# Adjacency product with residual and layer norm: the weight moved behind the product, two groups started together, rings of 6, 3 and 3, loops written out

**Trace summary.** How to read it: one execution, slowest core, us unless ns; L and a number is a source line. 1 busy time by engine, 2 the same in 40 slices (tenths; PEclk the granted TensorE clock), 3 DMA queues, 4 the chain that set the end, 5 groups by cost and what they waited for, 6 DMA issues and landing times.

```text
span 787.3 us, 9414 instructions
## 1 busy us (share of the span) xinstructions
PE 744.0 (95%) x3136; PEld 572.2 (73%) x3136; DVE 670.2 (85%) x640; ACT 519.4 (66%) x354; POOL 40.8 (5%) x20
## 2 busy tenths in 40 slices
PE   4889999999999999999999999999999999999996
PEld 3556777777887777777777877777777777777784
DVE  5998978989897897978879897897978878888996
ACT  5666666666766666666666666766666666666884
POOL 4663000000000000000000000000000000000000
PEclk9999999999999999999999999999999999999999
DMA  8999999999999999999999999999999999999993
GB/s 341 343 326 348 347 375 349 349 381 352 411 371 349 372 340 377 349 362 343 351 363 359 364 349 364 359 355 362 351 378 350 332 376 339 375 345 338 368 383 131
DMA packets 48824, 277.08 MB, mean 352 GB/s; under 512 B 5424, under 2 KB 5936, under 8 KB 18096
## 3 DMA queue, kind: packets, MB, share of 16 engines
q1 hardware_dynamic: 48816, 276.98, 94.8%
HBM read 272.76 MB, written 4.19 MB: 352 GB/s over the span
## 4 chain that ended last, share of the span: by engine, by line
DMA 43%; DVE 28%; ACT 12%; issue 9%; PE 6%; SPq 1%; DVEq 0%; ACTq 0%
DMA raw<-adj_l 43%; DVE a_lo L236 22%; ACT a_hi L188 12%; PE sums L343 2%; DVE h_full L297 2%; PE sums L337 2%; PE sums L339 2%; DVE z L243 1%; DVE stats L253 1%; DVE stats L247 0%; SPq L139 0%; DVE gap L257 0%; DVE o_sb L288 0%; DVE gap L262 0%; DVE newton L278 0%
## 5 line engine op out<-in xcount | busy, mean ns | idle before, releaser
L236 DVE TENSOR_TENSOR a_lo<-raw,a_hi 128x2048 fp32r<-128x2048 f32 (+1 forms) x304 | 588.0, 1954 | 98.8 <-ACT a_hi L188 96.7
L188 ACT ACTIVATE a_hi<-raw 128x2048 fp32r<-128x2048 f32 (+1 forms) x304 | 499.1, 1647 | 209.8 <-DMA raw<-adj_l 192.7
L337 PE MATMUL sums<-a_hi,h_hi 128*128 128x512 f32 x1024 | 405.7, 396 | 13.7 <-ACT a_hi L188 13.4
L339 PE MATMUL sums<-a_hi,h_lo 128*128 128x512 f32 x1024 | 400.3, 391 | 0.0
L343 PE MATMUL sums<-a_lo,h_hi 128*128 128x512 f32 x1024 | 295.3, 402 | 22.0 <-DVE a_lo L236 21.1
L343 PEld LDWEIGHTS sums<-a_lo,h_hi 128*128 128x128 f32 x1024 | 183.3, 188 | 97.5 <-DVE a_lo L236 64.2
L337 PEld LDWEIGHTS sums<-a_hi,h_hi 128*128 128x128 f32 x1024 | 192.7, 188 | 67.9 <-ACT a_hi L188 11.5
L339 PEld LDWEIGHTS sums<-a_hi,h_lo 128*128 128x128 f32 x1024 | 192.9, 188 | 39.6
L225 POOL TENSOR_TENSOR h_lo<-h_full,h_hi 128x512 fp32r<-128x512 f32 x16 | 40.6, 2538 | 26.9 <-ACT h_hi L203 26.9
L297 DVE TENSOR_TENSOR h_full<-x_sb,w_sb 128x512 f32<-128x512 f32 x16 | 26.2, 1639 | 8.0 <-DMA ident_sb<-ident_l 5.5
L203 ACT ACTIVATE h_hi<-h_full 128x512 fp32r<-128x512 f32 x16 | 10.1, 631 | 23.9 <-DVE h_full L297 23.9
(11 more groups left out here) (14 smaller groups left out, 22.6 us busy)
## 6 DMA issues: line engine op xcount, KB each, us to landing
raw<-adj_l SPq DMA_DIRECT2D x240, 1024.0 KB, 7.1
raw<-adj_l SPq DMA_DIRECT2D x64, 256.0 KB, 6.9
x_sb<-x_l SPq DMA_DIRECT2D x16, 256.0 KB, 4.7
out_l<-o_sb SPq DMA_DIRECT2D x15, 256.0 KB, 7.6
out_l<-o_sb SPq DMA_DIRECT2D x2, 128.0 KB, 1.7
w_sb<-w_l SPq DMA_DIRECT2D x1, 64.0 KB, 3.1
ident_sb<-ident_l SPq DMA_DIRECT2D x1, 64.0 KB, 3.8
```

The source lines that it names most:

```text
L188: act.activation(a_hi[:, slot, chunks], raw[:, slot, chunks], ACT.Copy).then_inc(hi_made, 1)
L236: vec.tensor_tensor(a_lo[:, slot, chunks], raw[:, slot, chunks], a_hi[:, slot, chunks].bitcast(F32), ALU.subtract).then_inc(lo_made, 1)
L337: pe.matmul(sums[:, bank], h_hi[:, k * CHUNKS + c], a_hi[:, slot, c], start=(k == 0 and c == 0), stop=False)
L339: pe.matmul(sums[:, bank], h_lo[:, k * CHUNKS + c], a_hi[:, slot, c], start=False, stop=False)
```

**Timings so far.**

| what | value |
|---|---|
| time, median of 3 runs | 789.64 us (787.66 to 790.35) |
| the profiled execution, span | 787.3 us |
| PE (matmul) busy | 744.0 us, 95% |
| DVE (VectorE) busy | 670.2 us, 85% |
| ACT (ScalarE) busy | 519.4 us, 66% |
| POOL (GpSimd) busy | 40.8 us, 5% |
| DMA | 277.08 MB, mean 352 GB/s over the span |
| share of the DMA engines' time taken by packets | 94.8% |
| chain that ended last | DMA 43%, DVE 28%, ACT 12%, issue 9%, PE 6% |

**Reference program.**

```python
# x (8192, 128) f32, adj (8192, 8192) f32 (about 0.1% of it non-zero, stored dense), W (128,)
hidden = x * W                      # W scales the columns of x
y = x + adj @ hidden
m = mean(y, axis=-1); v = var(y, axis=-1)
out = (y - m) / sqrt(v + 1e-5)
```

**Patch.** Five things are changed at once. (1) The weight no longer multiplies `x`: `x` itself is split into `x_hi` and `x_lo`, and the weight, as one number for each partition, is the scale of the copy from PSUM (`yT`). (2) The tiles of groups 0 and 1 alternate for the first 32 tiles, so a piece of `x` comes with every second tile. (3) The common ring of 4 becomes 6 slots of `raw`, 3 of `a_hi` and 3 of `a_lo`; PSUM has 4 banks for sums in place of 2. (4) The hardware loops over groups 1 to 14 are written out. (5) The first tile is loaded and split in four pieces; the last group's tiles are whole. Inside a tile, the products with the low part of `x` now follow the four high products.

```diff
-RING = 4
+RAW = 6
+HI = 3
+LO = 3
+XSEMS = 4
+BANKS = 4
+PAIR = 2
...
+    def tile_at(t):
+        if t < PAIR * TPG:
+            return t % PAIR, t // PAIR
+        return t // TPG, t % TPG
+    def last_tile(g):
+        return PAIR * TPG - PAIR + g if g < PAIR else (g + 1) * TPG - 1
+    def epilogue_from(g):
+        return last_tile(PAIR - 1) + g * (TPG // PAIR) if g < PAIR else last_tile(g)
+    def epilogue_of(t, after):
+        return [g for g in range(GROUPS - 1) if epilogue_from(g) + after == t]
-    def steps(g, k):
-        if isinstance(g, int) and g == GROUPS - 1:
-            return [(slice(c, c + 1), g * TPG + k * CHUNKS + c + 1) for c in range(CHUNKS)]
-        return [(slice(0, CHUNKS), g * TPG + (k + 1))]
+    def steps(t):
+        if t == 0:
+            return [(slice(c, c + 1), c + 1) for c in range(CHUNKS)]
+        return [(slice(0, CHUNKS), CHUNKS + t)]
...
# SyncE
-            with sp.Fori(1, GROUPS - 1) as g:
-                later_group(g)
-            later_group(GROUPS - 1)
+            def load(t):
+                g, k = tile_at(t)
+                if t >= RAW:
+                    sp.wait_ge(lo_made, made(t - RAW))
+                if t == 0:
+                    for c in range(CHUNKS):
+                        sp.dma_start(raw[:, 0, c], adj[0, :, c]).then_inc(first_loaded[c], 16)
+                else:
+                    sp.dma_start(raw[:, t % RAW], adj[g * TPG + k]).then_inc(tile_loaded[t % RAW], 16)
...
+            for t in range(TILES):
+                g, k = tile_at(t)
+                if g == 0:
+                    load_x(k)
+                load(t)
...
# ScalarE
+            def split_x(k):
+                cs = slice(k * CHUNKS, (k + 1) * CHUNKS)
+                act.wait_ge(x_loaded[k % XSEMS], 16 * (k // XSEMS + 1))
+                act.activation(x_hi[:, cs], x_sb[:, cs], ACT.Copy).then_inc(x_hi_made, 1)
+            def split_tile(t):
+                if t >= HI:
+                    act.wait_ge(tile_used, t - HI + 1)
...
-                act.activation(yT[:, :], sums[:, bank], ACT.Copy).then_inc(sums_copied, 1)
+                act.activation(yT[:, :], sums[:, g % BANKS], ACT.Copy, scale=w_sb[:, 0:1])\
+                   .then_inc(sums_copied, 1)
...
# VectorE
+            def split_tile(t):
+                if t >= LO:
+                    vec.wait_ge(tile_used, t - LO + 1)
+                for chunks, count in steps(t):
+                    vec.wait_ge(hi_made, count)
+                    vec.tensor_tensor(a_lo[:, t % LO, chunks], raw[:, t % RAW, chunks],
+                                      a_hi[:, t % HI, chunks].bitcast(F32), ALU.subtract).then_inc(lo_made, 1)
...
-            def hidden(k):
-                cs = slice(k * CHUNKS, (k + 1) * CHUNKS)
-                vec.wait_ge(x_loaded[k % 2], 16 * (k // 2 + 1))
-                if k >= 2:
-                    vec.wait_ge(h_lo_made, k - 1)
-                vec.tensor_tensor(h_full[:, k % 2], x_sb[:, cs],
-                                  w_sb[:, :].unsqueeze(1).to_broadcast([P, CHUNKS, F]),
-                                  ALU.mult).then_inc(h_made, 1)
...
# TensorE
+            def products(t):
+                g, k = tile_at(t)
+                bank = g % BANKS
...
+                for chunks, count in steps(t):
+                    pe.wait_ge(hi_made, count)
                     for c in range(chunks.start, chunks.stop):
+                        pe.matmul(sums[:, bank], x_hi[:, k * CHUNKS + c], a_hi[:, t % HI, c],
                                   start=(k == 0 and c == 0), stop=False)
...
+                for c in range(CHUNKS):
+                    pe.matmul(sums[:, bank], x_lo[:, k * CHUNKS + c], a_hi[:, t % HI, c],
+                              start=False, stop=False)
+                for chunks, count in steps(t):
+                    pe.wait_ge(lo_made, count)
                     for c in range(chunks.start, chunks.stop):
+                        mm = pe.matmul(sums[:, bank], x_hi[:, k * CHUNKS + c], a_lo[:, t % LO, c],
                                        start=False, stop=(k == TPG - 1 and c == CHUNKS - 1))
                 mm.then_inc(tile_used, 1)
```

More of the change, by code:

```diff
@@ L49 @@
 NORM_AFTER = 7
-STORE_AFTER = 15
+STORE_AFTER = 16
 def resnorm_program(nc, x, adj, w, ident, out):
@@ L59, in resnorm_program, with made @@
     BLOCKS = ROWS // P
-    LAPS = TPG // RING
-    assert F == P and TPG % RING == 0 and GROUPS * ROWS == NC * P
-    def steps(g, k):
-        if isinstance(g, int) and g == GROUPS - 1:
-            return [(slice(c, c + 1), g * TPG + k * CHUNKS + c + 1) for c in range(CHUNKS)]
-        return [(slice(0, CHUNKS), g * TPG + (k + 1))]
[L69 to L74, removed]
+    assert F == P and GROUPS * ROWS == NC * P
+    def tile_at(t):
[12 more added lines that the diff above has]
+        return [(slice(0, CHUNKS), CHUNKS + t)]
+    def made(t):
+        return CHUNKS + t
     with ExitStack() as ctx:
@@ L83, in resnorm_program @@
         x_sb = sb("x_sb", [P, NC, F])
[L84 to L87, removed]
+        x_hi = sb("x_hi", [P, NC, F], F32R)
+        x_lo = sb("x_lo", [P, NC, F], F32R)
+        w_sb = sb("w_sb", [P, 1])
         ident_sb = sb("ident_sb", [P, P])
-        raw = sb("raw", [P, RING, CHUNKS, ROWS])
-        a_hi = sb("a_hi", [P, RING, CHUNKS, ROWS], F32R)
-        a_lo = sb("a_lo", [P, RING, CHUNKS, ROWS], F32R)
+        raw = sb("raw", [P, RAW, CHUNKS, ROWS])
+        a_hi = sb("a_hi", [P, HI, CHUNKS, ROWS], F32R)
+        a_lo = sb("a_lo", [P, LO, CHUNKS, ROWS], F32R)
         yT = sb("yT", [P, ROWS])
@@ L103, in resnorm_program @@
         o_sb = sb("o_sb", [P, BLOCKS, F])
-        sums = ctx.enter_context(nc.psum_tensor("sums", [P, 2, ROWS], F32))
+        sums = ctx.enter_context(nc.psum_tensor("sums", [P, BANKS, ROWS], F32))
         turned = ctx.enter_context(nc.psum_tensor("turned", [P, BLOCKS, F], F32))
[L108 to L114, removed]
+        consts_loaded = sem("consts_loaded")
+        x_loaded = [sem(f"x_loaded{i}") for i in range(XSEMS)]
+        first_loaded = [sem(f"first_loaded{c}") for c in range(CHUNKS)]
+        tile_loaded = [sem(f"tile_loaded{s}") for s in range(RAW)]
+        x_hi_made = sem("x_hi_made")
+        x_lo_made = sem("x_lo_made")
         hi_made = sem("hi_made")
@@ L123, in resnorm_program @@
         rows_made = sem("rows_made")
+        rows_stored = sem("rows_stored")
         CONSTS = 2 * 16
@@ L127, in resnorm_program, with tile_landed @@
         VEC_STEPS = STATS_STEPS + 4
+        def tile_landed(t):
+            return 16 * (t // RAW + (0 if t % RAW == 0 else 1))
         block = ctx.enter_context(nc.Block())
@@ L132, in _, with load_x @@
         def _(sp):
[L133 to L139, removed]
+            def load_x(k):
+                if k >= XSEMS:
+                    sp.wait_ge(x_hi_made, k - XSEMS + 1)
+                cs = slice(k * CHUNKS, (k + 1) * CHUNKS)
+                sp.dma_start(x_sb[:, cs], x[:, cs]).then_inc(x_loaded[k % XSEMS], 16)
@@ L141, in store @@
+            def load(t):
[7 more added lines that the diff above has]
+                    sp.dma_start(raw[:, t % RAW], adj[g * TPG + k]).then_inc(tile_loaded[t % RAW], 16)
             def store(g, b0=0, b1=BLOCKS):
                 sp.wait_ge(rows_made, g * BLOCKS + b1)
-                sp.dma_start(out[g, :, b0:b1], o_sb[:, b0:b1]).then_inc(consts_then_rows, 16)
@@ L148, in _ @@
-            for k in range(TPG):
-                cs = slice(k * CHUNKS, (k + 1) * CHUNKS)
-                if k >= 2:
[L151 to L165, removed]
-            with sp.Fori(1, GROUPS - 1) as g:
-                later_group(g)
-            later_group(GROUPS - 1)
+                sp.dma_start(out[g, :, b0:b1], o_sb[:, b0:b1]).then_inc(rows_stored, 16)
+            for t in range(TILES):
[3 more added lines that the diff above has]
+                load(t)
+                if t == 1:
+                    sp.dma_start(w_sb[:, :], w).then_inc(consts_loaded, 16)
+                    sp.dma_start(ident_sb[:, :], ident).then_inc(consts_loaded, 16)
+                for done in epilogue_of(t, STORE_AFTER):
+                    store(done)
@@ L170, in _ @@
+            for done in range(GROUPS - 1):
+                if epilogue_from(done) + STORE_AFTER >= TILES:
+                    store(done)
             store(GROUPS - 1, 0, BLOCKS // 2)
             store(GROUPS - 1, BLOCKS // 2, BLOCKS)
-            sp.wait_ge(consts_then_rows, CONSTS + 16 * (GROUPS + 1))
+            sp.wait_ge(rows_stored, 16 * (GROUPS + 1))
         @block.scalar
         def _(act):
[L176 to L184, removed]
-                    else:
-                        act.wait_ge(tile_loaded[slot], (g * LAPS + (k // RING + 1)) * 16)
-                    act.activation(a_hi[:, slot, chunks], raw[:, slot, chunks], ACT.Copy).then_inc(hi_made, 1)
@@ L190, in copy_sums @@
-            def copy_sums(g, bank):
-                act.wait_ge(tile_used, (g + 1) * TPG)
```

(113 more changed lines are left out.)

**Estimate beforehand.** The prediction took the ring-of-four loop as the bound before and the loads' rate after: 743 us for 277 MB, 3 us before the first bytes and 15 us behind the last, 761 us; forecast 763 us, range 748 to 787 us.

**Effect.** Faster: a run takes 5.0% less time than it did.

| | before | after |
|---|---|---|
| time, median | 790.0 us | 746.88 us |
| ratio, 95% interval | | 0.9499 (0.9453 to 0.9546) |
| the profiled execution, span | 787.3 us | 745.1 us |
| PE busy | 744.0 us, 95% | 730.1 us, 98% |
| DMA, mean over the span | 352 GB/s | 372 GB/s |

The medians lie 43 us apart (746.88 / 790.0 is 0.945); the ratio in the table, with its interval, puts the gain at 36 to 43 us. One of the four timed runs of the changed kernel took 4118.75 us, for which no cause is known, and the other three took 746.58 to 746.91 us. The first view of after is its page: the span, the busy time of each engine, and the chain that ended last by engine.

A forecast was written before the change was run, and what follows sets the result against it.

The forecast's parts named there:

- this loop: Steady state, ring of four: load, rounding, subtraction, next load; one turn 11.5 to 11.8 us, 2.9 us per tile.
- the loads' rate with the ring opened: Middle: six raw slots let loads run at the DMA engines' own rate, about 375 to 385 GB/s at full share.
- the term of 743 us: Loads over the whole kernel: 277 MB at an estimated 373 GB/s takes 743 us.
- strongest way to the other side: Loads already at memory's 360 GB/s; longer end and instruction fetches make 792 us; slower by over 0.3% given 0.12.
- TensorE's sum: Whole kernel: 3136 matmuls at 0.231 us, 725 us, with some 8 before and 13 behind, 746 us, below the loads.
- The start: 25 to 50 us: VectorE limits loads to 340 GB/s; dropping the weight multiplication and spreading x lifts that.
- The longer end: End of the kernel: a whole last tile makes the two splits about 3 us longer than with 256 KB pieces.
- The written-out loops: Whole kernel: the written-out instruction stream's own fetches help make the slower case of 792 us.

**Why the prediction had the direction and mechanism right and the size too small.**

**The main cause is the raw ring of 6 slots.** Put into the kernel before with its loops written out, rings of 6 raw, 3 high and 3 low slots took it from 786.1 to 741.9 us; with the raw ring alone set back to 4 the changed kernel took 778.9 us, against 746.9, so the two slots alone are worth 32 us there. With 4 slots a load was issued only when the tile four places before had been rounded (1.93 us) and subtracted (2.30 us), and it landed 7.2 us later: a turn of about 11.6 us for four tiles, 2.9 us each. With 6 slots the loads run ahead, and from about 82 us on TensorE, at 2.80 us a tile, is what remains. The prediction named this loop and this effect.

**The step that failed: the loads' rate with the ring opened.** The prediction took the DMA engines' busy share of 0.96 at 369 GB/s for nearly full, and sized the gain by 375 to 385 GB/s: 743 us for the bytes, 761 us in all, stated as 763. The share does not measure what is left. The changed kernel loads at 416 to 422 GB/s from 12 to about 150 us, with tiles landing 12.7 us after issue between 30 and 75 us, and even the changed kernel with a raw ring of 4 reached 411 GB/s between 30 and 75 us, while pieces of x came beside the tiles, with the same 7.3 us to landing as at 360 GB/s later. So 360 GB/s was what the loop asked for, not what the engines could give. At 418 GB/s the 277 MB would take 663 us, so the term of 743 us was some 80 us too long and the loads are no longer the limit. The prediction's strongest way to the other side, that 360 GB/s was all that memory gives, falls by the same numbers. The Trainium skill has both readings: "DMA: Bandwidth & Descriptors", section "Where 436 GB/s comes from", says that for loads from HBM the HBM side (about 358 GB/s) binds; "HBM Reference", section "Specifications (TRN2)", says that a core streaming alone measures well above that share, about 425 GB/s. This trace agrees with the second, at 416 to 422 GB/s.

**TensorE's sum was the right bound, and it was set aside.** The prediction worked out 746 us for TensorE (0.231 us for a matmul, 725 us in all, 8 before and 13 behind) and said that it stays below the loads' 761. The profiled execution spans 745.1 us, and about 744 of them are 5.9 us to the first matmul, 730.1 us of TensorE and 8.2 us from the last copy to the end. That the sum came out within 1 us is luck. Its 0.231 us was an average over a stretch of the kernel before with waits in it. Where TensorE ran without a gap in that kernel, a matmul took 0.227 us: these two are 21 matmuls apart (start, us, what).

```profile
735.78 0.39 PE L339 MATMUL sums<-a_hi,h_lo 128*128 128x512 f32 x1
...
740.54 0.39 PE L339 MATMUL sums<-a_hi,h_lo 128*128 128x512 f32 x1
```

At that pace the same sum gives some 733 us, an estimate. The changed kernel's matmuls took 0.233 us, and the next point says why.

**What the prediction had not priced: the addresses.** With the weight as one number for each partition, and without the buffer for x times the weight, the tiles began at 32 bytes over a multiple of 128. A matmul then takes 0.233 us. With 32 unused bytes declared behind the weight, and nothing else, the changed kernel took 735.3 us at 0.229 us a matmul, its tiles starting 64 bytes over a multiple of 128; the kernel before with the new rings, and the change with the weight put back at the start, whose tiles start at multiples of 128 bytes, ran at 0.227 us. So the change gave back about 11.6 us of its own gain, and perhaps 6 to 7 us more (0.03 us for each of some 220 tiles of the middle, an estimate), which was not tested alone. The cost shows because TensorE has become the limit: with the raw ring at 4 and tiles at the same remainder the loop's 2.9 us a tile was still longer than TensorE's 2.80.

**The start: right, and small beside the rings.** The prediction said that VectorE limits the start and that the moved weight and the pairing lift it. The first 100 us hold 371 matmuls after and 317 before (the first one at 5.9 us against 10.0), a difference of 54 at 0.233 us, or 13 us. Undoing the pairing cost 4.5 us (739.8 against 735.3 us, both with the unused bytes). Putting the weight back left VectorE busy without a gap from 25 to 100 us and took 34 matmuls from the first 100 us, about 8 us; the kernel as a whole was still 9 us faster than the change, as its tiles start at multiples of 128 bytes again and its matmuls took 0.227 us.

**The longer end did not come.** The prediction charged 3 us for splitting a whole last tile. That is paid only if the last landing is what the end waits for. After, the loads run ahead of TensorE: the last tile landed some 21 us before the end of the span, where in the kernel before the last piece had landed about 12 us before it. From the last copy out of PSUM to the end it is 8.2 us in both kernels.

**The written-out loops**, which the prediction counted among the ways to a slower kernel, cost nothing: alone they took the kernel before to 0.9957 (0.9923 to 0.9991) of its time.

**What to carry to other kernels.**

A ring that is loaded, processed and loaded again has a turn time; divide it by the slots before looking at the bandwidth, and see whether the landing time changes when more bytes flow: if it stays (7.2 us at 360 GB/s, 7.3 us at 411), slots are missing, not bandwidth. Look for the slots in rings whose turn is short: here the rings for the high and the low parts gave up one slot each, and TensorE was still busy for 100 of 100 us in the middle. When a bound is lifted, work out the next one from its own rows and forecast that, rather than a slightly better value of the old one. When the same instructions slow down evenly after a change of buffers, compare the buffers' start addresses: 32 bytes of padding went with 11.6 us here.

**What the runs showed of the hardware that was not expected.**

The pace of back-to-back matmuls of 512 columns, without a gap on TensorE and at a granted clock of 1.00, followed the place of the tiles in SBUF: 0.233 us with starts at 32 bytes over a multiple of 128, 0.229 us at 64 over, 0.227 us at a multiple. Two more kernels, whose `a_hi` lies elsewhere, fit this: the kernel before, with `a_hi` from byte 152704 (a multiple of 128), took 0.227 us where it ran without a gap, and the changed kernel with a raw ring of 4, with `a_hi` from byte 148128 (32 over), took 0.233 us (12 matmuls in 2.80 us from 729.87 us on). This points to the remainder and not to the place as such. The 0.229 us was seen with one layout alone and on another chip than the other variations, and the step from 0.229 to 0.227 us was not tested alone. The splits that ScalarE and VectorE make of the same tiles did not change between the changed kernel and the one with the unused bytes. Here are the changed kernel's groups by line, engine and operation (busy, mean ns of one, idle before):

```profile
L235 DVE TENSOR_TENSOR a_lo<-raw,a_hi 128x2048 fp32r<-128x2048 f32 (+1 forms) x259 | 586.3, 2276 | 89.7 <-ACT a_hi L189 88.9
L189 ACT ACTIVATE a_hi<-raw 128x2048 fp32r<-128x2048 f32 (+1 forms) x259 | 491.5, 1898 | 189.2 <-PE sums L324 164.7
L314 PE MATMUL sums<-a_hi,x_hi 128*128 128x512 f32 x1024 | 284.2, 399 | 6.9 <-ACT a_hi L189 6.7
```

The same groups of the kernel with the unused bytes:

```profile
L236 DVE TENSOR_TENSOR a_lo<-raw,a_hi 128x2048 fp32r<-128x2048 f32 (+1 forms) x259 | 585.6, 2276 | 78.8 <-ACT a_hi L190 78.3
L190 ACT ACTIVATE a_hi<-raw 128x2048 fp32r<-128x2048 f32 (+1 forms) x259 | 491.2, 1897 | 176.6 <-PE sums L325 149.5
L315 PE MATMUL sums<-a_hi,x_hi 128*128 128x512 f32 x1024 | 280.2, 395 | 7.3 <-ACT a_hi L190 7.2
```

2276 and 1898 ns against 2276 and 1897 on VectorE and ScalarE, but 399 against 395 on TensorE, whose records overlap and so are longer than the pace. The Trainium skill, "SBUF — State Buffer", section "Operand start alignment", says that an operand must start at a multiple of its element size, and that this is about legality, its runs having timed nothing. All the starts here keep that rule, and the time of a matmul still differed: 0.233, 0.229 and 0.227 us. Why is open. The busy share of the DMA engines did not show what they had left either: 0.96 at 360 GB/s, 0.98 at 373, 1.02 at 418.
